# Graph attention and routed experts: foreign edges masked by rows of address bits in the select products

## The chip, the cores and the metric

One core of a Trainium2 chip runs the kernel. The metric is device time in microseconds of one execution. The engines are TensorE (PE in the profile, with its weight loads as PEld), VectorE (DVE), ScalarE (ACT), GpSimd (POOL) and SyncE (SP), which issues transfers.

## The reference, cut to what matters

Two layers over 12500 nodes with 256 features. First a graph attention layer (GATv2, 4 heads of 64) over 200000 edges sorted by target node, with 16 edge attributes and a self edge per node. Then a gate, again a graph attention (4 heads, 4 experts, 131072 edges), that picks two of four experts for each node.

```python
s = leaky_relu(x_l[src] + x_r[dst] + e_feat, 0.2)
alpha = einsum("ehc,hc->eh", s, att)            # one score per edge and head
amax = segment_max(alpha, dst)                  # largest score per target node
ex = exp(alpha - amax[dst])
out = segment_sum(ex / denom[dst] * x_l[src], dst)
```

The second layer has the same softmax over the edges of a target, with a maximum per target and head. The change is in how both loops find the maximum per target.

## The kernel before, in words

Nodes stand in 98 blocks of 128. The edges of a block are laid in tiles of 128 edges, and a loop step ("group") handles four tiles: 439 groups in the graph loop, 281 in the expert loop. The loop body is written out for eight groups and repeated. The engines run in order, each on its own list, and hand work over by semaphores. `t` is the group, `u` the next one, `b` the one before.

A record of an edge has the source node, the place of its target within its block (0 to 127, or -1 for a filler) and the attributes. From the place VectorE makes a one-hot matrix `oh` (L1063, edges by nodes), TensorE transposes it (L881) and ScalarE copies it to `ohT` (L996). ScalarE also makes `pen` from it (L997): 0 where edge and node belong together and -1e30 elsewhere, in bf16.

The maximum: VectorE splits the 16 scores of an edge (four tiles by four heads) in a high and a low bf16 half, `score_split`, 32 columns (L1101, L1102). TensorE transposes them (`score_transpose`, L915), VectorE copies the result to `scoreT` (`turn`, L1108), 32 rows by 128 edges. For each tile `penalty` (L921) writes 0 or -1e30 into a bank of four heads by 128 edges, with a product of 512 columns. Then `masked` (L928) adds the scores with four products of 128 columns, one for each head. Its stationary operand is a column of `select`, repeated 128 times, that picks and adds the two halves of one score. `tile_max` (L1113) on VectorE takes the maximum over the edges, for each node and head. There are two banks, so tile 2 waits until tile 0 has been read (semaphore `m_read`), tile 3 until tile 1 has.

The order on TensorE in a graph group: penalties 0 and 1; a wait for `scoreT`; masked 0 and 1; transposes of group t+2; penalty and masked of tile 2, then of tile 3; `linear`; `aggregate` of group t-1 for the first pair of tiles (L948); `sums` of t+2 for the first pair (L896, L898); `aggregate` for the second pair; `edge_max` (L939); `sums` for the second pair (L896, L898, L902: three products a tile); score transpose of t+1. On VectorE: the registers of the group, `shift` (L1068), `add_rows` (L1081), the maxima, `pair_max` (L1164), `scale_old` (L1125), `maximum`, `weigh` (L1088), `total` (L1096 to L1102), `add_new` (L1131), `onehots` (L1063), `turn`.

The expert loop has the same parts (`penalty` L1703, `masked` L1710, `tile_max` L1872, `edge_max` L1720, score copy L1860, `aggregate` L1729, `sums` L1690) with small sums, and a share of its groups carries a unit of hidden-layer and output products of the experts (L1575, L1586) between its own. Half of the 196 units run in the node stage ahead of it, 98 in this loop.

Before the graph loop edges are sorted into records by POOL's scatter (L551). POOL writes the records of the second graph during the first (L615), and gathers source rows in each group (L866).

## Time and profile before

| what | value |
|---|---|
| time, median of 3 runs | 13380.57 us (13359.28 to 13380.88) |
| the profiled execution, by its own time | 13373.14 us |
| its span | 13371.5 us |
| mean granted TensorE clock over the span | 0.818 |
| PE busy | 10303.7 us (77%) |
| PEld busy | 7539.7 us (56%) |
| DVE busy | 8979.0 us (67%) |
| ACT busy | 4326.9 us (32%) |
| POOL busy | 5702.7 us (43%) |

A share is of the whole span and mixes stages. A matmul counts as busy for its whole passage, so a busy PE is not one at its peak. A clock of 1.00 is 2.4 GHz, one of 0.50 is 1.2 GHz. In an answer in order of time a row begins with start and length in us, and ends with the idle time of the engine before it and what ended that. Consecutive instructions of one kind are merged (x8).

### The profile page before, as it was taken

What the parts mean: (1) busy time and instruction counts of PE and PEld (TensorE: products, weight loads), DVE (VectorE), ACT (ScalarE), POOL (GpSimd) and SP (SyncE); (2) the same over time, 40 slices, a digit from 0 to 9 for tenths busy, and PEclk for the clock granted to TensorE, in tenths of its full rate; (3) what the DMA queues carried; (4) which work ended last, traced back from release to release, by engine and by line L of the source; (5) the groups of instructions that cost most, each with busy time, mean ns of one, the idle gap of its engine ahead of it and who ended that gap; (6) DMA issues with size and microseconds to landing.
All of it is one profiled execution on the core that took longest, in us unless ns stands there. A gap on an engine that the chain in (4) does not pass through costs nothing. (4 is left out here: it accounts for less than half of the span.)

```text
span 13371.5 us, 205927 instructions
## 1 busy us (share of the span) xinstructions
PE 10303.7 (77%) x50905; PEld 7539.7 (56%) x50905; DVE 8979.0 (67%) x27212; ACT 4326.9 (32%) x13620; POOL 5702.7 (43%) x5877
## 2 busy tenths in 40 slices
PE   0000177279999999999999998888899999999993
PEld 0000033156666666666666666777677777777771
DVE  7788777277777777777777777555455545556667
ACT  0000011045555555555555554444222222221110
POOL 0477777756666666663323232000222222223332
PEclk9999966589999999999999998999766666665555
DMA  1011133122222222222222223222211100100015
GB/s 68 7 12 12 25 74 72 33 63 67 67 68 66 66 66 69 66 66 66 67 67 67 68 68 67 73 72 72 27 15 15 14 14 14 15 14 9 6 29 207
DMA packets 1019683, 680.65 MB, mean 51 GB/s; under 512 B 623675, under 2 KB 944436, under 8 KB 1018609
## 3 DMA queue, kind: packets, MB, share of 16 engines
q0 software_dynamic: 207744, 280.57, 9.9%
q1 hardware_dynamic: 688102, 274.97, 8.4%
q10 hardware_dynamic: 123274, 120.20, 2.8%
q14 instruction: 526, 4.30, 0.1%
q8 instruction: 37, 0.61, 0.0%
HBM read 523.31 MB, written 151.85 MB: 50 GB/s over the span
## 5 line engine op out<-in xcount | busy, mean ns | idle before, releaser
L866 POOL DMA_INDIRECT wide<-xl_table,rec x1756 | 1690.5, 963 | 2493.2 <-PE bank L948 1973.6
L1667 POOL DMA_INDIRECT wide<-gate_table,rec x1124 | 1123.3, 999 | 2511.8 <-PE bank L1729 1788.1
L551 POOL DMA_INDIRECT records<-staged_rec,staged_slot x1563 | 1677.6, 1073 | 504.8 <-issue 463.7
L1023 ACT ACTIVATE wide<-wide,weight 128x65 f32<-128x65 f32 x7024 | 1783.2, 341 | 14.2
L1113 DVE TENSOR_REDUCE tmax<-bank 128x4 f32<-128x512 f32 x1756 | 1151.3, 686 | 136.5 <-PE bank L928 136.2
L483 PE MATMUL bank<-arena,ones 128*128 128x98 f32 x4 | 1.5, 471 | 1576.1 <-DVE arena L410 1576.1
L896 PE MATMUL bank<-wide 128*128 128x256 f32 x3512 | 1190.6, 423 | 3.6 <-ACT attrT L998 1.4
L615 POOL DMA_INDIRECT records<-staged_rec,staged_slot x1024 | 1035.4, 1011 | 333.9 <-issue 306.4
L948 PE MATMUL bank<-wide 128*128 128x277 f32 x3512 | 1130.4, 449 | 1.7 <-ACT wide L1023 1.7
L898 PE MATMUL bank<-we_store,attrT 76*128 76x256 f32 x3512 | 1107.0, 398 | 0.0
L1872 DVE TENSOR_REDUCE tmax<-bank 128x4 f32<-128x512 f32 x1124 | 749.9, 688 | 463.7 <-PE bank L1710 370.6
L1015 ACT ACTIVATE weight<-shifted 128x16 f32<-128x16 f32 x439 | 94.9, 216 | 2634.7 <-DVE shifted L1068 2614.6
L1575 PE MATMUL bank<-arena,wide 128*128 (+1 forms) x3136 | 943.9, 467 | 0.0
L483 PEld LDWEIGHTS bank<-arena,ones 128*128 128x128 f32 x4 | 1.0, 311 | 1576.9 <-DVE arena L410 1330.8
L1575 PEld LDWEIGHTS bank<-arena,wide 128*128 128x128 f32 x3136 | 741.8, 242 | 159.4 <-issue 19.2
L921 PE MATMUL bank<-pen,ident_b 128*128 128x512 bf16 x1756 | 631.8, 401 | 207.2 <-DVE tmax L1113 207.2
L898 PEld LDWEIGHTS bank<-we_store,attrT 76*128 76x128 f32 x3512 | 719.4, 205 | 113.2
L896 PEld LDWEIGHTS bank<-wide 128*128 128x128 f32 x3512 | 670.3, 207 | 195.3 <-ACT attrT L998 70.7
L948 PEld LDWEIGHTS bank<-wide 128*128 128x128 f32 x3512 | 700.1, 210 | 129.5 <-issue 2.5
L1710 PEld LDWEIGHTS bank<-scoreT,select 32*128 32x128 bf16 x4496 | 381.7, 125 | 549.1 <-DVE scoreT L1860 344.9
L1710 PE MATMUL bank<-scoreT,select 32*128 32x128 bf16 x4496 | 585.7, 289 | 136.3 <-DVE scoreT L1860 136.0
L448 DVE TENSOR_TENSOR_SCAN arena<-arena 128x320 f32<-128x320 f32 (+4 forms) x784 | 656.4, 879 | 50.3 <-DVE arena L444 0.2
(285 smaller groups left out, 21144.6 us busy)
## 6 DMA issues: line engine op xcount, KB each, us to landing
wide<-xr_table SPq DMA_DIRECT2D x878, 128.0 KB
y_table<-wide ACTq DMA_DIRECT2D x196, 256.0 KB, 2.2
arena<-y_table SPq DMA_DIRECT2D x49, 1024.0 KB, 8.1
records<-staged_rec,staged_slot POOLq DMA_INDIRECT x2587
wide<-xl_table,rec POOLq DMA_INDIRECT x1756
wide<-adst_table SPq DMA_DIRECT2D x1124, 2.0 KB
wide<-gate_table,rec POOLq DMA_INDIRECT x1124
records<-wide SPq DMA_DIRECT2D x4, 4170.5 KB, 25.7
```

The source lines that it names most:

```text
L551: nc.gpsimd.indirect_dma_start(out=out_rows, out_offset=bass.IndirectOffsetOnAxis(ap=staged_slot[0:r, o, j:j + 1], axis=0), in_=staged_rec ...
L615: nc.gpsimd.indirect_dma_start(out=out_rows, out_offset=bass.IndirectOffsetOnAxis(ap=staged_slot[:, 0, j:j + 1], axis=0), in_=staged_rec2[ ...
L866: nc.gpsimd.indirect_dma_start(out=tab[:, o, j * g.row:j * g.row + g.width], out_offset=None, in_=xl_table, in_offset=bass.IndirectOffsetO ...
L896: nc.tensor.matmul(dst, ohT[:, o, j, :], trow[:, t.half, p * FEAT:(p + 1) * FEAT], start=True, stop=False)
L898: last = nc.tensor.matmul(dst, attrT[:, o, :], we_sb[:, j, :], start=False, stop=p not in ROWS_ON_PE)
L948: last = nc.tensor.matmul(AGG[p][:, 0:g.acc], oh[:, o, j, :], tab[:, o, j * g.row + HEADS:(j + 1) * g.row], start=(j % 2 == 0), stop=(j % ...
L1023: last = nc.scalar.activation(row, row, ACT.Copy, scale=weight[:, j * HEADS + h:j * HEADS + h + 1])
L1113: nc.vector.tensor_reduce(tmax[:, j, :], MASKED[j % 2][:, :].rearrange("p (h e) -> p h e", h=HEADS), AX.X, ALU.max).then_inc(s.m_read, 1)
L1575: last = nc.tensor.matmul(into[half][:, (c % 2) * 2 * P:(c % 2 + 1) * 2 * P].rearrange("p (t n) -> p t n", t=2), w[:, r, c * P:(c + 1) * P ...
L1667: nc.gpsimd.indirect_dma_start(out=tab2[:, o, j * g.width:(j + 1) * g.width], out_offset=None, in_=gate_table, in_offset=bass.IndirectOffs ...
L1710: last = nc.tensor.matmul(MASKED[j % 2][:, h * P:(h + 1) * P], select[:, c:c + 1].broadcast_to([2 * GROUP * HEADS, P]), scoreT[:, t.half, ...
L1872: nc.vector.tensor_reduce(tmax[:, j, :], MASKED[j % 2][:, :].rearrange("p (h e) -> p h e", h=HEADS), AX.X, ALU.max).then_inc(s.m_read, 1)
```

## The change

The place of an edge's target is written in another form: place v becomes the float 2^23 + 128 * 127 - 127 v, whose low bits differ from node to node, and a filler gets the float 2^23 + 2^14. In each group VectorE takes 15 bits of that word for each of four tiles (`bits`, an AND with a mask, 128x60 int32) and converts them into 60 more columns of `score_split` (`bit_rows`, 128x60), which so has 92 columns. The transpose and `scoreT` have 92 rows. `select` is now a matrix of 92 rows by 128 nodes for each tile and head, made once ahead of the loops: beside the two rows that add the score's halves it holds for each node and bit a large negative number where an edge's bit speaks against that node. So each select product gives the masked score by itself. The penalty products, `pen` and ScalarE's activation for it are gone, in both loops. In the graph loop the second pair's `sums` is split: tile 2 stands ahead of the score transpose, tile 3 behind it. In the expert loop VectorE has one more wait for its own work ahead of `low`. `pool_scatter2` has one more operation for each chunk of 32 columns.

```diff
+BITS = 15
 NEG = -1.0e30
 GROUP = 4
 PAIR = 2
+SPLIT = 2 * GROUP * HEADS
+ROWS = SPLIT + GROUP * BITS
+MARK = float(2 ** 23)
+OUTSIDE = float(2 ** 23 + 2 ** 14)
 NODE_EXPERTS, LOOP_EXPERTS = (0, 1), (2, 3)
 ROWS_ON_PE = (1,)
...
-        pen = sb("pen", [P, SLOTS, GROUP * P], BF16)
         attrT = sb("attrT", [GROUP * G1.words, SLOTS, P])
         sums_sb = staged_attr[:, :, :].rearrange("p o n -> p (o n)")[:, 0:GROUP * FEAT]
         score = sb("score", [P, SLOTS, GROUP * HEADS])
-        score_split = sb("score_split", [P, 2, 2 * GROUP * HEADS], BF16)
-        scoreT = sb("scoreT", [2 * GROUP * HEADS, 2, P], BF16)
-        select = sb("select", [2 * GROUP * HEADS, GROUP * HEADS], BF16)
+        score_split = sb("score_split", [P, 2, ROWS], BF16)
+        scoreT = sb("scoreT", [ROWS, 2, P], BF16)
+        select = sb("select", [ROWS, GROUP * HEADS, P], BF16)
+        bits_i = sb("bits_i", [P, GROUP, BITS], I32)
+        bit_mask = sb("bit_mask", [P, BITS], I32)
+        bit_scale = sb("bit_scale", [P, BITS])
+        bit_node = sb("bit_node", [P, 1], I32)
+        iota_v = sb("iota_v", [P, P])
         tile_base = sb("tile_base", [P, GROUP * HEADS])
         pair_max = sb("pair_max", [P, PAIR, HEADS])
-        score_hi = sb("score_hi", [P, 2, GROUP * HEADS], BF16)
-        score_lo = sb("score_lo", [P, 2, GROUP * HEADS], BF16)
         tmax = sb("tmax", [P, GROUP, HEADS])
         old_max = sb("old_max", [P, GROUP, HEADS])
         new_max = sb("new_max", [P, SLOTS, GROUP * HEADS])
...
-            def penalty(t, j):
+            def masked(t, j):
 
                 wait(pe, s.m_read, t.g * GROUP + (j - 1))
-                pj = pen[:, t.slot, j * P:(j + 1) * P]
-                nc.tensor.matmul(MASKED[j % 2][:, :].rearrange("p (h e) -> p h e", h=HEADS), ident_b[:, :],
-                                 pj.unsqueeze(1).broadcast_to([P, HEADS, P]), start=True, stop=False)
-
-            def masked(t, j):
-
                 for h in range(HEADS):
-                    c = j * HEADS + h
-                    last = nc.tensor.matmul(MASKED[j % 2][:, h * P:(h + 1) * P],
-                                            select[:, c:c + 1].broadcast_to([2 * GROUP * HEADS, P]), scoreT[:, t.half, :], start=False, stop=(h == HEADS - 1))
+                    last = nc.tensor.matmul(MASKED[j % 2][:, h * P:(h + 1) * P], select[:, j * HEADS + h, :],
+                                            scoreT[:, t.half, :], start=True, stop=True)
                 last.then_inc(s.m_psum, 1)
 
             def edge_max(t):
@@ -952,16 +993,13 @@
...
             def body(t, left):
                 start = isinstance(t.g, int) and t.g == 0
-                penalty(t, 0)
-                penalty(t, 1)
                 wait(pe, s.scoreT, t.g + 1)
                 masked(t, 0)
                 masked(t, 1)
                 if left >= 2:
                     transposes(t.near(2))
-                for j in (2, 3):
-                    penalty(t, j)
-                    masked(t, j)
+                masked(t, 2)
+                masked(t, 3)
                 if left >= 1:
                     linear(t.near(1))
                 if not start:
@@ -972,9 +1010,11 @@
                     aggregate(t.near(-1), 1)
                 edge_max(t)
                 if left >= 2:
-                    sums(t.near(2), 1)
+                    sums(t.near(2), 1, (2,))
                 if left >= 1:
                     score_transpose(t.near(1))
+                if left >= 2:
+                    sums(t.near(2), 1, (3,))
             for g0 in (0, 1):
                 transposes(step_of(g0))
                 sums(step_of(g0), 0)
@@ -994,7 +1034,6 @@
...
                 nc.scalar.copy(ohT[:, o, :, :].rearrange("p j e -> p (j e)"), OHT[:, :]).then_inc(s.ohT, 1)
-                nc.scalar.activation(pen[:, o, :], OHT[:, :], ACT.Copy, bias=NEG, scale=-NEG).then_inc(s.ohT, 1)
                 nc.scalar.copy(attrT[:, o, :], MISC[0:GROUP * G1.words, 0:P]).then_inc(s.ohT, 1)
...
+            def bits(t):
+
+                v.wait_ge(s.rec[t.rec], t.rec_uses * 16 + 16)
+                w = rec[:, t.rec, 0:GROUP * g.words].rearrange("p (j w) -> p j w", w=g.words)[:, :, 1:2]
+                n.add(nc.vector.tensor_tensor(bits_i[:, :, :], w.broadcast_to([P, GROUP, BITS]),
+                                              bit_mask[:, :].unsqueeze(1).broadcast_to([P, GROUP, BITS]), ALU.bitwise_and))
+
+            def bit_rows(t):
+
+                n.add(nc.vector.tensor_copy(score_split[:, t.half, SPLIT:ROWS], bits_i[:, :, :].rearrange("p j c -> p (j c)")))
 
...
+                bit_rows(t)
                 n.link(nc.vector.tensor_reduce(sc, sums_sb[:, :].rearrange("p (c d) -> p c d", d=DIMS), AX.X, ALU.add))
                 n.link(nc.vector.tensor_tensor(sc, sc, tile_base[:, :], ALU.add))
                 n.link(nc.vector.tensor_copy(score_split[:, t.half, 0:GROUP * HEADS], sc))
-                nc.vector.tensor_tensor(score_split[:, t.half, GROUP * HEADS:], sc, score_split[:, t.half, 0:GROUP * HEADS],
+                nc.vector.tensor_tensor(score_split[:, t.half, GROUP * HEADS:SPLIT], sc, score_split[:, t.half, 0:GROUP * HEADS],
                                         ALU.subtract).then_inc(s.split, 1)
...
                 n.add(nc.vector.tensor_tensor(pair_max[:, :, :], tm[:, :, 0, :], tm[:, :, 1, :], ALU.max))
+                if left >= 1:
+                    bits(u)
                 if not start:
                     scale_old(b, before_regs, 0)
...
                 u, b = t.near(1), t.near(-1)
+                if left >= 1:
+                    bits(u)
                 tile_max(t, (0, 1))
                 if not start:
...
                 tile_max(t, (3,))
                 if left >= 1:
                     n.wait()
+                    bit_rows(u)
                     high(u)
                 if not start:
                     weighted(b)
                 if left >= 1:
+                    n.wait()
                     low(u)
                 wait(v, s.me_psum, t.g - (SLOTS - 1))
...
+            v.wait_ge(bit_consts, 1)
+            miss = nxh[:, :, :, :].rearrange("p o t f -> p (o t f)")
+            miss_rows = miss[:, 0:GROUP * ROWS].rearrange("p (j r) -> p j r", j=GROUP)
+            bits_f, chosen = miss[:, 512:512 + BITS], miss[0:ROWS, 640:640 + GROUP * HEADS]
+            n.link(nc.vector.memset(miss_rows, 0.0))
+            n.link(nc.vector.tensor_tensor(bits_i[:, 0, :], bit_node[:, :].broadcast_to([P, BITS]), bit_mask[:, :],
+                                           ALU.bitwise_and))
+            n.link(nc.vector.tensor_copy(bits_f, bits_i[:, 0, :]))
+            n.link(nc.vector.memset(bits_f[:, BITS - 1:BITS], 2.0 ** (BITS - 1)))
+            for j in range(GROUP):
+                n.add(nc.vector.tensor_tensor(miss_rows[:, j, SPLIT + j * BITS:SPLIT + (j + 1) * BITS], bits_f,
+                                              bit_scale[:, :], ALU.mult))
+            n.link(nc.vector.tensor_tensor(chosen, ident[0:ROWS, 0:GROUP * HEADS],
+                                           ident[0:ROWS, GROUP * HEADS:2 * GROUP * HEADS], ALU.add))
+            v.sem_inc(miss_made, 1)
+            v.wait_ge(miss_T, 1)
+            for j in range(GROUP):
+                c = slice(j * HEADS, (j + 1) * HEADS)
+                n.link(nc.vector.tensor_tensor(
+                    select[:, c, :], banks[3][0:ROWS, j * P:(j + 1) * P].unsqueeze(1).broadcast_to([ROWS, HEADS, P]),
+                    chosen[:, c].unsqueeze(2).broadcast_to([ROWS, HEADS, P]), ALU.add))
             t = nh[:, :, :, :].rearrange("p o t f -> p (o t) f")
             n.link(nc.vector.tensor_tensor(t[:, 0:2, :], wlr_sb[:, :, 0:FEAT],
                                            att_linear[:, :].unsqueeze(1).broadcast_to([P, 2, FEAT]), ALU.mult))
@@ -765,6 +806,14 @@
...
+                settle(pool, s_settled)
+                nc.gpsimd.tensor_scalar(rv[:, :, 1:2].bitcast(F32), rv[:, :, 1:2].bitcast(F32),
+                                        -float(P - 1), MARK + P * (P - 1), ALU.mult, ALU.add).then_inc(staged2, 1)
+                wait(pool, staged2, k * 2)
```

## Rows read from the trace of the kernel before

**Rows 1.** Busy time by stretch: length; engines; TensorE clock; DMA share; GB/s.

```profile
2762.00:8302.00 5540.00, 5131.00 (x27974) 3752.23 (x27971) 4249.36 (x11815) 2867.36 (x10510) 2726.82 (x2860) 0.93 0.26 67
9500.00:12000.00 2500.00, 2379.30 (x11913) 1851.61 (x11911) 1261.69 (x6042) 699.72 (x1376) 730.56 (x732) 0.69 0.10 15
12000.00:13000.00 1000.00, 978.60 (x4551) 722.17 (x4550) 621.60 (x2982) 146.41 (x390) 361.62 (x360) 0.52 0.10 8
```

**Rows 2.** Waits of VectorE to 8302 us: total, times, longest.

```profile
DVE scoreT L1108 <- PE bank L915: 402.0, 438, 3.4
DVE gate_rows L2145 <- POOLq L566: 260.8, 1, 260.8
```

**Rows 3.** An ordinary graph group in time order: start, length, instruction, idle before.

```profile
6013.61 0.44 PEld L928 LDWEIGHTS bank<-scoreT,select 32*128 32x128 bf16 x8 [0.42 <-DVE scoreT L1108]
...
6016.28 1.34 DVE L1113 TENSOR_REDUCE tmax<-bank 128x4 f32<-128x512 f32 x2 [0.21 <-PE bank L928]
...
6023.18 0.17 DVE L1102 TENSOR_TENSOR score_split<-score,score_split 128x16 bf16<-128x16 f32 x1
...
6023.28 0.44 DVE L1131 TENSOR_TENSOR arena<-arena,bank 128x277 f32 x1
...
6024.52 0.09 PEld L915 LDWEIGHTS bank<-ident_b,score_split 128*32 128x32 bf16 x1 [0.33 <-issue]
...
6024.79 0.21 DVE L1108 COPY scoreT<-bank 32x128 bf16<-32x128 bf16 x1 [0.47 <-PE bank L915]
6025.22 0.44 PEld L928 LDWEIGHTS bank<-scoreT,select 32*128 32x128 bf16 x8 [0.42 <-DVE scoreT L1108]
...
6026.33 1.28 DVE L1113 TENSOR_REDUCE tmax<-bank 128x4 f32<-128x512 f32 x2
```

**Rows 4.** Instruction groups: busy, mean ns; idle time before them.

```profile
L866 POOL DMA_INDIRECT wide<-xl_table,rec x1756 | 1690.5, 963 | 2493.2 <-PE bank L948 1973.6 <-issue 492.8 <-DMA rec<-records 26.8
...
L896 PE MATMUL bank<-wide 128*128 128x256 f32 x3512 | 1190.6, 423 | 3.6 <-ACT attrT L998 1.4 <-issue 1.4
...
L1088 DVE TENSOR_TENSOR staged_attr<-staged_attr,att_sb 128x512 f32<-128x512 f32 x878 | 601.8, 685 | 9.9 <-issue 6.2 <-ACT staged_attr L1010 1.9
...
L928 PEld LDWEIGHTS bank<-scoreT,select 32*128 32x128 bf16 x7024 | 402.1, 95 | 407.2 <-issue 220.9 <-DVE scoreT L1108 186.3
...
L921 PEld LDWEIGHTS bank<-pen,ident_b 128*128 128x128 bf16 x1756 | 134.9, 97 | 407.6 <-DVE tmax L1113 327.4 <-issue 10.4
...
L1096 DVE TENSOR_TENSOR tile_base<-bank,wide 128x16 f32<-128x16 f32 x439 | 76.5, 174 | 16.7
```

**Rows 5.** A graph group at the loop's edge, in time order.

```profile
5995.11 0.44 PEld L928 LDWEIGHTS bank<-scoreT,select 32*128 32x128 bf16 x8 [0.42 <-DVE scoreT L1108]
...
5999.14 0.17 DVE L1068 TENSOR_TENSOR shifted<-score,bank 128x16 f32<-128x16 f32 x1 [4.25 <-issue]
```

**Rows 6.** Busy time by stretch, behind an edge and in a fall.

```profile
5998.00:6002.00 4.00, 2.54 (x11) 1.43 (x11) 2.17 (x5) 2.62 (x10) 2.92 (x3) 0.50 0.07 19
6028.60:6031.90 3.30, 3.30 (x9) 2.56 (x9) 2.81 (x12) 3.30 (x13) 2.69 (x3) 0.50 0.02 1
```

**Rows 7.** TensorE at the end of the group with that fall.

```profile
6038.26 0.51 PE L928 MATMUL bank<-scoreT,select 32*128 32x128 bf16 x6
```

**Rows 8.** An expert-loop group without hidden-layer work, in time order.

```profile
12617.13 0.59 PE L1703 MATMUL bank<-pen,ident_b 128*128 128x512 bf16 x1
...
12617.65 0.60 PE L1710 MATMUL bank<-scoreT,select 32*128 32x128 bf16 x4
...
12618.29 0.69 DVE L1872 TENSOR_REDUCE tmax<-bank 128x4 f32<-128x512 f32 x1 [0.64 <-PE bank L1710]
...
12619.36 0.69 DVE L1872 TENSOR_REDUCE tmax<-bank 128x4 f32<-128x512 f32 x1 [0.30 <-PE bank L1710]
```

**Rows 9.** An expert-loop group with hidden-layer work, TensorE.

```profile
10021.43 0.39 PE L1703 MATMUL bank<-pen,ident_b 128*128 128x512 bf16 x1
...
10021.76 0.39 PE L1710 MATMUL bank<-scoreT,select 32*128 32x128 bf16 x4
```

98 lines of the change are left out of this document (57 added, 41 removed).

## The prediction

> **What bounds the kernel now.** I read the page first (its span and engine shares stand in the table above), then stretches of the span, to find how long each loop lasts and at which TensorE clock [rows 1]. The profiled execution took 13373.14 us by its own time, 1.6 us more than its span and 0.06% under the median of 13380.57; every sum below starts from 13373. The graph loop is 5540 us for 439 groups of four tiles, 12.65 us a group (438 steps), and runs at 0.93 of the full TensorE clock. The expert loop has 281 groups: at first with hidden-layer work between them (clock 0.69), later without (0.52) [rows 1]. Before the graph loop POOL's scatter sets the pace; nothing of it changes but small constants, which I cost at nothing: VectorE waits 260.8 us for that scatter at its end [rows 2], and that wait hides the new fold of the select rows.
>
> Next the waits of VectorE up to the end of the graph loop [rows 2]: in that loop the one for L1108 is the longest that has TensorE at its other end. Then one ordinary group in order of time [rows 3]. VectorE and TensorE hand work to each other. An ordinary group is 11.61 us, from 6013.61 to 6025.22. In it VectorE waits at two places that this change touches: 0.47 us for the transposed scores (L1108), and 0.21 us for tile 2's products (L1113), since tile 2's penalty product runs between VectorE's release and its select products. Beside these two waits VectorE's largest idle time is its register loads. So an ordinary group is close to VectorE's own work.
>
> Two other kinds of group exist. Each eighth group (54 of them, the loop body holds eight) VectorE halts 4.25 us at the loop's edge, the clock falls to the lower level (1.2 GHz), and the group takes 18.50 us, from 5995.11 to 6013.61 [rows 3, 5, 6]. In some others the clock is 0.50 for about 3.4 us and the group takes 13.04 us [rows 6, 7]. Their number follows: 5540 less 54 x 18.50 leaves 4541 us for 384 groups, 11.83 each; 0.22 above 11.61 is 84 us, or 59 such falls at 1.43 us.
>
> **The change part by part, graph loop.** (1) Four penalty products a group leave TensorE, 512 columns each. The first two lay in the shadow of VectorE's copy. The other two stood between VectorE's read of a bank and the next select products. (2) The 16 select products stay; they feed 92 rows and no longer 32, with 128 columns as before. A weight load of 32 rows and 128 columns takes 95 ns [rows 4]; I take the same for 92 rows, since the load of the penalty product, with 128 rows and 128 columns, has a mean of 97 ns [rows 4]. (3) ScalarE loses one 128x512 activation a group. TensorE's products with a source that ScalarE prepares waited 1.4 us for it in the whole loop [rows 4], so this is worth nothing by itself. (4) One tile of sums moves behind the score transpose. It fills the 0.70 us between L915 at 6024.52 and L928 at 6025.22 [rows 3], where now the first two penalty products lie, and it lets VectorE's copy go as soon as VectorE reaches it. The 0.47 us wait disappears. (5) VectorE gets two instructions a group of 128x60 elements: the bitwise AND and its conversion.
>
> Price of (5): a 128x16 operation lasts 174 ns, a 128x512 one 685 ns, so 1.03 ns an element [rows 4]. In the queue the 16-element one costs 0.10 us (L1102 at 6023.18, L1131 at 6023.28 [rows 3]); with 44 more elements 0.145 us. Two make 0.29 us. No row shows an int32 AND of this form. Below it is bounded by nothing; above, 0.40 us each is my upper end, between the 174 and the 685 ns rows. I take 0.145, because every small VectorE row lies near the line between those two.
>
> Ordinary group: -0.47 (L1108's wait) -0.21 (L1113's wait) +0.29 = -0.39 us. What is late next is VectorE itself. TensorE is then not late: the split scores are ready at 6023.35 now, and would be at 23.35 - 0.21 + 0.29 = 23.43; transpose and six products of the moved tile (about 1.4 us) end near 24.9, and VectorE needs the first select products only after its copy, register loads, shift and addition, near 26.33 - 0.39 = 25.9 (L1113) [rows 3]. TensorE now waits in order for the split before the transpose, and the moved tile is queued behind that wait; the half microsecond of slack covers it. POOL's gathers wait for TensorE already, 1973.6 of their 2493.2 us [rows 4]: one more small POOL operation in each of 32 chunks is hidden. 384 x 0.39 = 150 us.
>
> Edge group: after the halt TensorE is the late one, at 1.2 GHz. A penalty product costs it 0.52 us at that clock (12617.13 to 12617.65, from the expert loop [rows 8]). Two make 1.04; of the 0.70 us between transpose and first select product some 0.5 goes. 1.54 x 54 = 83 us.
>
> Falls: the one shown begins 3.4 us after the first select product of its group, behind select products, transposes, penalty products and waits for VectorE [rows 6, 7]. In that stretch the penalty products go, the select products feed more rows, and a dense tile of sums is set ahead of it. Between none and all 59 falls saved (0 to 84 us), I take two thirds, 57 us. That is a choice. A half-clock stretch costs only TensorE's time; a fall that stays is priced at 1.43 us as now.
>
> The Trainium skill, "TensorE: Matmul & The Clock Gate", section "A second HAM failure mode: psum-queue depth-cycling", says that short idle spells of TensorE between groups of products make its clock go to and fro between its levels. The 4.25 us halt with the fall around it agrees [rows 5, 6]; whether it holds for waits under 1 us is open. By that rule this change, which takes filler out, would end at the time of the slow rival below.
>
> **Expert loop.** Without hidden-layer work the clock is at its lower level, and the order is: edge-max products, penalty 2 at 12617.13, select 2 at 12617.65, VectorE's maximum at 12618.29, and tile 3's maximum at 12619.36 [rows 8]. The score copy is late here because of VectorE's chain behind tile 3's maximum, so the first two penalty products are worth nothing. Select 2 moves to 17.13, its maximum to 17.77. Select 3 starts 0.53 later and is done for VectorE at about 18.3; VectorE, after 0.6 us of tile 2 and the small leaky-relu, starts it at 18.45: 0.91 us earlier. The conversion costs 0.145 on that path; the AND sits where VectorE waits anyway. 0.77 x 183 groups = 141 us. In the 98 groups with hidden-layer work (196 units, half of them in the node stage) TensorE is late throughout, and two penalty products at the full clock cost 0.33 us each (10021.43 to 10021.76) [rows 9]: 0.64 x 98 = 63 us. ScalarE's removed activation is hidden there too.
>
> Sum: 150 + 83 + 57 + 141 + 63 = 494 us; 13373 - 494 = 12879, against the median 3.7% less.
>
> **The rivals.** (a) Falls stay as they are: 57 us less gained, 12936. For it: their cause may be VectorE's waits, which partly stay. (b) VectorE's new instructions are dear, 0.40 us each: 0.51 x 384 = 196, and 0.255 x 183 = 47 in the expert loop: 12879 + 243 = 13122. For it: they sit on the engine that becomes the bound. Against: no row of that size is so slow. (c) The graph loop's ordinary groups gain nothing, because TensorE's in-order wait for the split with the moved tile behind it takes the place of the waits removed; with no fall saved either, 12879 + 150 + 57 = 13086. It decides if the split is more than about 0.5 us later than I think. (d) One fall in every ordinary group: 13373 - 437 - 84 = 12852 with no fall at all, plus 384 x 1.43 = 549: 13401, 0.15% over the median and so no difference. (e) Slower: TensorE's clock falls twice in each ordinary group, once behind the select products, which have lost the penalty products, once at the new wait before the transpose. 12852 + 768 x 1.43 = 13950. For it: the clock already falls at that first place, and the change takes four 512-column products out of it. Against: it falls there in only 59 of 384 groups now. It decides from (13373 - 12852) / 1.43 = 364 falls, about one a group.
>
> **How the numbers follow.** Forecast 0.45; (a) 0.20; (b) 0.13; (c) 0.07; (d) 0.05; (e) 0.10. All but (d) and (e) are faster by over 0.2%: 0.85; within 0.2% 0.05; slower 0.10. A difference of 0.2% is about what a measurement of this kernel can tell from none. Low end: new VectorE instructions at nothing (0.29 x 384 = 111, 0.145 x 183 = 27) and all falls gone (27): 12879 - 165 = 12714, rounded to 12710. High end: (b), 13120, which takes in (a) and (c). This leaves out (d) and (e), 0.15.
>
> **What would show it.** Right: in ordinary groups L1108's counterpart waits for nothing, the period is near 11.2 us, edge groups near 17.0, the late expert groups 10.1 instead of 10.9, the graph loop's clock at or above 0.93. Wrong: a period that is short only at the lower clock (a clock under 0.9 in the graph loop), new VectorE instructions over 0.25 us, or TensorE idle before the transpose for more than 1 us in ordinary groups.

## The result, and the profile after

The changed kernel takes 12343.82 us (median of 4, 12339.35 to 12346.81), the kernel before 13377.13 in the same comparison: a ratio of 0.923, interval 0.9214 to 0.9246. The gain is 1033 us, twice the 494 forecast, and the time lies below the range. The profiled execution took 12341.39 us, span 12339.7, mean clock 0.778. That this mean is lower than the 0.818 of the kernel before says nothing of the loops: from 500 to 1500 us, where TensorE does nothing, the granted clock reads 1.00 in the one trace and 0.50 in the other, and other executions of the kernel before had a mean of 0.764 to 0.820 at the same time.

First the stretches of the changed kernel: graph loop, expert loop with and without hidden-layer work (columns as in [rows 1]).

```profile
2740.00:7590.00 4850.00, 4376.30 (x26251) 3466.34 (x26249) 4252.91 (x12695) 2659.12 (x10055) 2762.12 (x2895) 0.96 0.30 77
8740.00:11000.00 2260.00, 1932.51 (x11159) 1746.79 (x11160) 1297.87 (x6387) 597.71 (x1190) 723.47 (x733) 0.71 0.11 16
11000.00:11990.00 990.00, 815.49 (x4544) 751.31 (x4543) 687.73 (x3381) 115.38 (x332) 383.83 (x384) 0.53 0.12 16
```

I measure each loop in the profiled execution, from its first to its last score transpose. The graph loop went from 5540 to 4849 us (691 less, 290 forecast), the expert loop from 3578 to 3252 (326 less, 204 forecast). The clock of the graph loop rose from 0.93 to 0.96.

Its instruction groups, those that answer to [rows 2, 4] and the two new ones of each loop:

```profile
L913 POOL DMA_INDIRECT wide<-xl_table,rec x1756 | 1706.1, 972 | 1764.7 <-PE bank L989 1195.7 <-issue 540.6 <-DMA rec<-records 27.2
L969 PEld LDWEIGHTS bank<-scoreT,select 92*128 92x128 bf16 x7024 | 444.3, 99 | 369.8 <-DVE tmax L1164 303.0 <-DVE scoreT L1159 1.1 <-issue 0.8
L1133 DVE TENSOR_TENSOR bits_i<-rec,bit_mask 128x60 int32<-128x60 int32 x439 | 94.3, 215 | 0.0
L1159 DVE COPY scoreT<-bank 92x128 bf16<-92x128 bf16 x439 | 94.1, 214 | 22.2 <-PE bank L963 22.1
L1138 DVE CAST score_split<-bits_i 128x60 bf16<-128x60 int32 x439 | 80.1, 182 | 0.0
L963 PEld LDWEIGHTS bank<-ident_b,score_split 128*92 128x92 bf16 x439 | 51.9, 118 | 356.9 <-DVE score_split L1153 355.4
L1903 DVE TENSOR_TENSOR bits_i<-rec,bit_mask 128x60 int32<-128x60 int32 x281 | 62.0, 221 | 92.2 <-issue 92.1
```

VectorE's 402.0 us in front of the score copy have become 22.2. TensorE now waits in their place (L963). A weight load of 92 rows lasts 99 ns, as assumed from the 95 of 32 rows.

Where an ordinary group's time went can be read on VectorE alone, from one marker to the next. The kernel before, VectorE in order of time (with the copy at 6024.79 of [rows 3]):

```profile
6014.00 0.17 DVE L1068 TENSOR_TENSOR shifted<-score,bank 128x16 f32<-128x16 f32 x1 [0.61 <-issue]
...
6017.65 0.17 DVE L1164 TENSOR_TENSOR pair_max<-tmax 128x8 f32<-128x8 f32 x1
...
6021.43 0.17 DVE L1096 TENSOR_TENSOR tile_base<-bank,wide 128x16 f32<-128x16 f32 x1
...
6025.54 0.17 DVE L1068 TENSOR_TENSOR shifted<-score,bank 128x16 f32<-128x16 f32 x1 [0.54 <-issue]
```

The changed kernel, VectorE, the same markers, copy to copy:

```profile
6008.48 0.21 DVE L1159 COPY scoreT<-bank 92x128 bf16<-92x128 bf16 x1
6008.69 0.17 DVE L1107 TENSOR_TENSOR shifted<-score,bank 128x16 f32<-128x16 f32 x1
...
6012.07 0.17 DVE L1215 TENSOR_TENSOR pair_max<-tmax 128x8 f32<-128x8 f32 x1
...
6015.84 0.17 DVE L1146 TENSOR_TENSOR tile_base<-bank,wide 128x16 f32<-128x16 f32 x1
...
6018.88 0.21 DVE L1159 COPY scoreT<-bank 92x128 bf16<-92x128 bf16 x1
```

| from, to | before | after | difference |
|---|---|---|---|
| shift, pair maximum (the four maxima) | 3.65 | 3.38 | -0.27 |
| pair maximum, tile base (holds the AND after) | 3.78 | 3.77 | -0.01 |
| tile base, score copy (holds the conversion after) | 3.36 | 3.04 | -0.32 |
| score copy, shift (the register loads lie here) | 0.75 | 0.21 | -0.54 |
| the group | 11.54 | 10.40 | -1.14 |

The last part is what the forecast left out. Before, VectorE waited 0.47 us for the transposed scores, copied them, and only then came to its register loads: 0.54 us in which nothing ran. Behind a copy that does not wait, the loads are no longer seen.

An expert group without hidden-layer work is 9.95 us, 11502.75 to 11512.70, and was 10.93 (10.1 forecast). TensorE of the changed kernel at the lower clock:

```profile
11502.75 1.90 PE L1775 MATMUL bank<-wide 128*128 128x20 f32 x8 [0.51 <-DVE wide L1920]
...
11508.65 1.81 PE L1766 MATMUL bank<-new_max,wide 128*128 128x4 f32 x8
...
11510.32 1.01 PE L1757 MATMUL bank<-scoreT,select 92*128 92x128 bf16 x8
...
11512.70 1.47 PE L1775 MATMUL bank<-wide 128*128 128x20 f32 x6 [0.51 <-DVE wide L1920]
```

### The profile page after: what moved, and what is told of

It is laid out like the page before. It is cut to its first block and busy times, and to the rows that moved or that the text cites. A ratio compares the mean times of both kernels' runs of the same rounds, so it can differ in the third digit from the quotient of the medians.

```text
span 12339.7 us, 201921 instructions
## 1 busy us (share of the span) xinstructions
PE 8853.9 (72%) x48029; PEld 7117.0 (58%) x48029; DVE 9043.3 (73%) x28665; ACT 3969.0 (32%) x12900; POOL 5720.9 (46%) x5940
## 5 line engine op out<-in xcount | busy, mean ns | idle before, releaser
L1164 DVE TENSOR_REDUCE tmax<-bank 128x4 f32<-128x512 f32 x1756 | 1093.8, 682 | 11.7 <-PE bank L969 5.8
L945 PE MATMUL bank<-we_store,attrT 76*128 76x256 f32 x3512 | 1068.4, 385 | 0.0
L989 PE MATMUL bank<-wide 128*128 128x277 f32 x3512 | 1055.9, 425 | 2.2 <-ACT wide L1062 2.2
L1629 PE MATMUL bank<-arena,wide 128*128 (+1 forms) x3136 | 881.1, 443 | 0.0
L1925 DVE TENSOR_REDUCE tmax<-bank 128x4 f32<-128x512 f32 x1124 | 747.3, 686 | 161.8 <-PE bank L1757 148.1
L1757 PE MATMUL bank<-scoreT,select 92*128 92x128 bf16 x4496 | 527.3, 290 | 411.5 <-DVE scoreT L1913 402.9
L1629 PEld LDWEIGHTS bank<-arena,wide 128*128 128x128 f32 x3136 | 706.5, 230 | 122.7
L945 PEld LDWEIGHTS bank<-we_store,attrT 76*128 76x128 f32 x3512 | 686.1, 195 | 99.9
L989 PEld LDWEIGHTS bank<-wide 128*128 128x128 f32 x3512 | 659.8, 198 | 115.8 <-issue 3.0
L969 PE MATMUL bank<-scoreT,select 92*128 92x128 bf16 x7024 | 639.8, 226 | 104.5 <-DVE tmax L1164 100.1
L1757 PEld LDWEIGHTS bank<-scoreT,select 92*128 92x128 bf16 x4496 | 434.4, 140 | 460.9 <-issue 416.2
L943 PEld LDWEIGHTS bank<-wide 128*128 128x128 f32 x3512 | 588.9, 196 | 182.2 <-ACT attrT L1037 69.4
```

The costliest lines, as they stand in the source:

```text
L943: nc.tensor.matmul(dst, ohT[:, o, j, :], trow[:, t.half, p * FEAT:(p + 1) * FEAT], start=True, stop=False)
L945: last = nc.tensor.matmul(dst, attrT[:, o, :], we_sb[:, j, :], start=False, stop=p not in ROWS_ON_PE)
L989: last = nc.tensor.matmul(AGG[p][:, 0:g.acc], oh[:, o, j, :], tab[:, o, j * g.row + HEADS:(j + 1) * g.row], start=(j % 2 == 0), stop=(j % ...
L1164: nc.vector.tensor_reduce(tmax[:, j, :], MASKED[j % 2][:, :].rearrange("p (h e) -> p h e", h=HEADS), AX.X, ALU.max).then_inc(s.m_read, 1)
L1629: last = nc.tensor.matmul(into[half][:, (c % 2) * 2 * P:(c % 2 + 1) * 2 * P].rearrange("p (t n) -> p t n", t=2), w[:, r, c * P:(c + 1) * P ...
L1757: last = nc.tensor.matmul(MASKED[j % 2][:, h * P:(h + 1) * P], select[:, j * HEADS + h, :], scoreT[:, t.half, :], start=True, stop=True)
```

## The experiments

Times are medians of 4 runs, ratios against the kernel before on the same chip; the loop columns are from the one profiled execution of each kernel, from first to last score transpose. The diffs below are shortened to the lines that matter; a + is what the experiment adds.

| kernel | us | ratio, interval | graph loop | expert loop |
|---|---|---|---|---|
| before | 13377 | 1 | 5540 | 3578 |
| after | 12344 | 0.923 (0.9214 to 0.9246) | 4849 | 3252 |
| e4, before, registers later | 12989 | 0.9711 (0.9693 to 0.9729) | 5158 | 3576 |
| e8, before, sums split | 13017 | 0.9719 (0.9703 to 0.9735) | 5192 | 3577 |
| e9, before, both orders | 13003 | 0.9712 (0.9696 to 0.9728) | 5165 | 3579 |
| e12, before, 92 rows | 12843 | 0.9597 (0.9581 to 0.9613) | 5309 | 3276 |
| e13, before, 92 rows and sums split | 12504 | 0.9345 (0.9329 to 0.936) | 4971 | 3277 |
| e1, after, sums whole | 12756 | 0.9533 (0.9516 to 0.955) | 5250 | 3255 |
| e2, after, products back, graph | 12632 | 0.9441 (0.9424 to 0.9459) | 5130 | 3255 |
| e2, after, products back, expert | 12345 | 0.9228 (0.9213 to 0.9243) | 4849 | 3254 |
| e3, after, 32 rows | 12589 | 0.941 (0.9393 to 0.9428) | 4953 | 3384 |
| e14, e3 with one repeated column | 12575 | 0.9398 (0.9382 to 0.9413) | 4941 | 3383 |
| e5, after, no bits | 12250 | 0.9157 (0.9142 to 0.9172) | 4755 | 3245 |
| e6, after, registers later | 12349 | 0.9228 (0.9213 to 0.9244) | 4837 | 3262 |
| e10, after, activation back | 12444 | 0.9295 (0.9279 to 0.931) | 4937 | 3254 |
| e7, after, body of 16, graph | 12258 | 0.9157 (0.9142 to 0.9173) | 4750 | 3267 |
| e11, after, body of 16, both | 12239 | 0.914 (0.9125 to 0.9155) | 4748 | 3247 |

**The order alone.** e1 takes the split of the sums out of the changed kernel:

```diff
-                    sums(t.near(2), 1, (2,))
+                    sums(t.near(2), 1)
                 if left >= 1:
                     score_transpose(t.near(1))
-                if left >= 2:
-                    sums(t.near(2), 1, (3,))
```

> The changed kernel, with the second pair's sums whole again ahead of the score transpose in the graph loop. Theory T (order): an ordinary graph group went from 11.54 to about 10.4 us mainly because VectorE's score copy no longer waits for the transpose, and because the register loads queued behind that copy (0.54 us of idle time before the shift, before) are then read ahead while the one-hot instruction runs. Then this kernel's ordinary group is 11.1 to 11.3 us, VectorE waits again at the score copy and again about 0.5 us before the shift in most groups, and the time is near 12343 + 384 x 0.8 = 12650. Rival P (fewer products): the gain is TensorE's four missing products, and the order is a detail: 12343 to 12400, ordinary group at most 10.5.

It costs 412 us, more than the 307 of the theory. Ordinary groups take 11.39 us on average, from score transpose to score transpose (10.47 in the changed kernel), edge groups 16.15 (15.28). Waits of VectorE in e1, 3000 to 7500 us (total, times, longest):

```profile
DVE shifted L1105 <- issue: 368.9, 373, 4.5
DVE scoreT L1157 <- PE bank L963: 209.0, 203, 2.5
```

The same line of the changed kernel, and below it that of the kernel before:

```profile
DVE shifted L1107 <- issue: 244.4, 102, 4.3
```

```profile
DVE shifted L1068 <- issue: 349.8, 354, 5.1
```

So with whole sums the register loads stand open again in nearly every group. The falls of the clock are back too. Outside the edge groups the clock records have 75 low stretches in the kernel before, 4 in the changed one and 91 in e1, counted by the group in which one begins. One of them in e1, and TensorE just ahead of it:

```profile
6058.80:6062.10 3.30, 3.30 (x11) 2.62 (x10) 2.74 (x13) 3.30 (x14) 0.00 (x0) 0.50 0.05 18
```

```profile
6057.90 0.40 PE L969 MATMUL bank<-scoreT,select 92*128 92x128 bf16 x4 [0.51 <-DVE tmax L1162]
```

That 0.51 us is TensorE's longest idle time in the 12 us before this fall. At the prediction's 1.43 us each (an estimate), 87 falls more are 124 of the 412 us.

e4 leaves the kernel before as it is and moves only VectorE's register loads of the graph loop behind the add of the rows:

```diff
-                else:
-                    r8 = register_blocks(mybir.EngineType.DVE, g, (t.g - 1) * GROUP, 2 * GROUP)
                     add_rows(u, 0)
+                else:
+                    r8 = register_blocks(mybir.EngineType.DVE, g, (t.g - 1) * GROUP, 2 * GROUP)
                 tile_max(t, range(GROUP))
```

> The kernel before, with VectorE's loads of its eight block registers moved in the graph loop's body from the head to behind the first add_rows, a 0.69 us instruction; nothing else changes. Theory T: register loads cost 0.54 us a group only because they stand behind an instruction that waits (the score copy), and are free behind a long one. Then the idle time before the shift falls to under 0.1 us in ordinary groups, the group is 0.3 to 0.5 us shorter where TensorE lets it, and the time is 13377 - 384 x 0.4 = 13220. Rival P: VectorE is not what sets the group before the change, TensorE is: within 0.3% of 13377.

388 us by this move alone, by the medians of the table: over twice the 154 of its theory, and more than 384 times the 0.54 us that it closes (207). The falls are most of the rest: one is left outside the edge groups, of 75, about 106 us at 1.43 us each (an estimate). VectorE in e4, in order of time, and in a second fence its wait over 3000 to 7500:

```profile
6011.50 0.21 DVE L1108 COPY scoreT<-bank 32x128 bf16<-32x128 bf16 x1 [0.33 <-PE bank L915]
6011.64 0.15 DVE L1068 TENSOR_TENSOR shifted<-score,bank 128x16 f32<-128x16 f32 x1
```

```profile
DVE shifted L1068 <- issue: 157.8, 48, 4.3
```

The copy still waits 0.33 us, and the shift follows 0.14 us behind it, not 0.75. The 48 waits that are left are one for each jump of the loop in that stretch. e6 makes the same move in the changed kernel:

> The changed kernel with VectorE's register loads of the graph loop moved behind the first add_rows as in run e4_registers_later, which took 395 us off the kernel before. Theory T: in the changed kernel these loads are already read ahead behind the one-hot instruction, because the score copy waits for nothing, so nothing is left to gain in ordinary groups; only where the idle time before the shift is still there (about 50 groups of 0.9 us beside the edges) something is: 12343 - 50 = 12290, and at most 0.5%. Rival: the loads still cost VectorE's time somewhere in each group: -0.3 x 384 = -115 us or more, 12220.

It gives nothing, where the theory still hoped for 50 us beside the edges: there the loads are hidden. e8 splits the sums in the kernel before, and e9 does both.

> The kernel before, penalties and 32-row select products kept, with one edit of the change alone: in the graph loop the fourth tile's sum goes behind the score transpose. Theory (the graph loop was set by the chain scores, score transpose, score copy with VectorE's register loads behind it): the copy waits shorter, part of the 0.5 us of register loads comes to lie beside work, about 13100 us (13000 to 13250). Rival (TensorE is filled by the penalties, so that an earlier transpose only moves the wait to the products): 13300 us or more.

> The kernel before with the sums split and with VectorE's register loads of the graph loop moved behind the add of the rows (12989 us by itself). Theory (both orders serve the same gap, the wait of the score copy and what is queued behind it): 12900 us (12850 to 12990), less than 140 us beyond the register loads alone. Rival (two separate gains, which add up; the split was worth 412 us when it was taken out of the changed kernel): 12600 us.

e4 alone gives 388 us, e8 alone 376 (2.81% of 13377), both together no more than one of them (0.9711, 0.9719, 0.9712). They serve the same gap. That the two would add up is refuted, although e9, at 13003 us, lies 13 us above the theory's range.

**The rows alone.** e3 lets the select products of the changed kernel read 32 of the 92 rows, so the mask is left out:

```diff
-                    last = nc.tensor.matmul(MASKED[j % 2][:, h * P:(h + 1) * P], select[:, j * HEADS + h, :],
-                                            scoreT[:, t.half, :], start=True, stop=True)
+                    last = nc.tensor.matmul(MASKED[j % 2][:, h * P:(h + 1) * P], select[0:SPLIT, j * HEADS + h, :],
+                                            scoreT[0:SPLIT, t.half, :], start=True, stop=True)
```

> The changed kernel, with select products in both loops that read only the 32 rows of the scores: the mask is left out, so maxima run over all edges of a tile and the output is not the reference's. All instructions stay, with 128x32 operands in place of 128x92. Theory R (rows): the clock's short falls vanished from the graph loop (82 groups with one before, none after beside the edges) because the select products feed 92 rows. Then the falls come back at the same place, in 60 groups or more, the low stretches behind the edges are longer than 6.8 us again, and the time is 12343 + 150 to 250. Rival O (order): they vanished since the groups have fewer waits and a tile of sums at the head; then time and clock stay within 0.3% of the changed kernel.

Fewer rows cost 245 us, 132 of them in the expert loop. The time is as the theory had it, its reason is not: the falls did not come back (5 low stretches outside the edge groups, where it asked for 60); only those behind the edges grew, from 6.8 to 8.5 us on average. Ordinary graph groups take 10.64 us in place of 10.47, edge groups 15.98 in place of 15.28. e12 does the reverse in the kernel before: penalties and order stay, the 60 new rows are zero. e13 adds the split.

```diff
-        score_split = sb("score_split", [P, 2, 2 * GROUP * HEADS], BF16)
-        scoreT = sb("scoreT", [2 * GROUP * HEADS, 2, P], BF16)
-        select = sb("select", [2 * GROUP * HEADS, GROUP * HEADS], BF16)
+        score_split = sb("score_split", [P, 2, 92], BF16)
+        scoreT = sb("scoreT", [92, 2, P], BF16)
+        select = sb("select", [92, GROUP * HEADS], BF16)
```

> The kernel before with one thing of the change alone: the score rows and the select products go over 92 rows instead of 32, the 60 new ones zero; penalties, activation and order stay. Theory (in the expert loop it is the change between operands of 32 and of 128 rows that costs, 58 times a group's products; with the penalties put back beside 92 rows its groups took 11.62 us, before 12.78): expert loop 325 us shorter, graph loop 0 to 100 us shorter, 13000 us (12900 to 13080). Rival (rows are worth only what 32 rows cost in the changed kernel, 132 us in the expert loop, and the rest of its gain came from the penalties leaving): 13200 us or more.

> The kernel before with both: 92 rows, and the fourth tile's sum behind the score transpose. Theory (two separate causes that add up, 0.9719 of the time for the order): the time of the run with 92 rows alone, less 370 us, about 12640 us (12560 to 12720); what is then left to the changed kernel is the penalties and the activation in the graph loop, less the mask's two instructions. Rival (the rows shorten the same chain in the graph loop, so that the order gives less beside them): 12800 us or more.

(The "58 times" in the first of these is a slip; nothing rests on it.) Rows that hold only zeros give some 540 us, more than the theory asked for: 302 in the expert loop (325 asked), 231 in the graph loop (0 to 100 asked). In the graph loop ordinary groups go from 11.88 to 11.52 us, 138 us in all, and no low stretch outside the edge groups is left of 75, which at 1.43 us a fall is about 107 of them (an estimate); edge groups go from 18.04 to 16.32, 93 us. With the split as well the kernel before comes to 12504, 340 less than e12, so order and rows nearly add up (376 and 340), and the changed kernel is only 160 us faster still.

Where the rows act is seen on TensorE. e12 without hidden-layer work, at the lower clock:

```profile
12100.42 0.59 PE L1702 MATMUL bank<-pen,ident_b 128*128 128x512 bf16 x1
12100.42 0.10 PEld L1709 LDWEIGHTS bank<-scoreT,select 92*128 92x128 bf16 x1
...
12100.80 0.63 PE L1709 MATMUL bank<-scoreT,select 92*128 92x128 bf16 x4
...
12101.23 0.63 PE L1702 MATMUL bank<-pen,ident_b 128*128 128x512 bf16 x1
...
12101.65 0.63 PE L1709 MATMUL bank<-scoreT,select 92*128 92x128 bf16 x4
...
12102.08 0.42 PE L1679 MATMUL bank<-ident,wide 128*128 128x128 f32 x1
```

The same place in the kernel before (its first two rows are in [rows 8], at 12617.13 and 12617.65):

```profile
12617.65 0.34 PEld L1710 LDWEIGHTS bank<-scoreT,select 32*128 32x128 bf16 x4 [0.44 <-issue]
...
12618.18 0.61 PE L1703 MATMUL bank<-pen,ident_b 128*128 128x512 bf16 x1
...
12618.72 0.60 PE L1710 MATMUL bank<-scoreT,select 32*128 32x128 bf16 x4
12619.26 1.11 PE L1680 MATMUL bank<-ident,wide 128*128 128x128 f32 x4
```

Read it from start to start. Before: 0.52, 0.53, 0.54, 0.54 us, 2.13 in all. With 92 rows: 0.38, 0.43, 0.42, 0.43, together 1.66. The products are as long as before; the steps are 0.12 us shorter (0.47 / 4). In e12 the first weight load of the select stands at the start of the penalty product, 12100.42, and runs under it. With 32 rows it stands at 12617.65, where its product begins, with 0.44 us of idle time ahead of it. At the full clock the step from penalty to select is 0.33 us with 32 rows [rows 9]; in e12's graph loop it is 0.23:

```profile
6002.20 0.39 PE L920 MATMUL bank<-pen,ident_b 128*128 128x512 bf16 x1 [0.52 <-DVE tmax L1112]
...
6002.43 0.39 PE L927 MATMUL bank<-scoreT,select 92*128 92x128 bf16 x4
```

So each change between an operand of 32 rows and one of 128 costs TensorE 0.10 to 0.12 us, and a group of the kernel before has six (ahead of and behind the select products, at three places). As an estimate, at 0.12 us over 280 groups they are 202 of the 302 us of the expert loop. In e3 a group has four, as the select products of tiles 2 and 3 follow each other: 134 us, and 132 were measured. That the sums come so near is in part luck, as the loop's two stretches show for the kernel before: 180 groups of which every second has hidden-layer work, and 70 groups behind the last such work, each from one score copy to another. First the kernel before, then e12:

```profile
9547.94:12006.33 2458.39, 2339.86 (x11701) 1820.67 (x11700) 1240.71 (x5941) 687.49 (x1350) 718.85 (x721) 0.69 0.10 15
12158.02:12918.70 760.68, 745.30 (x3431) 545.96 (x3430) 483.14 (x2311) 98.38 (x280) 281.72 (x281) 0.50 0.10 6
```

```profile
9312.13:11538.37 2226.24, 2048.57 (x11701) 1711.71 (x11700) 1224.32 (x5941) 677.16 (x1350) 718.66 (x721) 0.74 0.10 16
11673.97:12397.50 723.53, 689.53 (x3431) 558.75 (x3430) 483.62 (x2311) 98.39 (x280) 282.48 (x281) 0.50 0.09 7
```

At the same clock, 0.50, a group goes from 10.87 to 10.34 us: 0.53, less than six times 0.12. Beside the hidden-layer work it goes from 13.66 to 12.37: 1.29, and there the clock rose from 0.69 to 0.74. e3 is as uneven: against the changed kernel it costs 0.26 us a group in the one stretch and 0.56 in the other. How much of that is clock, and what else changes beside the hidden-layer products, stays open. The Trainium skill, "TensorE: Matmul & The Clock Gate", section "Step-by-step: what each phase is for", says that TensorE pulls a weight load ahead of running products where the row groups don't conflict or the load goes to the background buffer, and that the number of rows doesn't matter for the time of a load. For the load by itself the trace agrees (95 and 99 ns). The pull-ahead is seen in e12, at 12100.42, but not where an operand of 32 rows meets one of 128; there the number of rows does matter, and the measurement decides.

e14 asks whether it was the stored operand in place of one repeated column (its mask is left out as in e3):

```diff
-select[0:SPLIT, j * HEADS + h, :]
+select[0:SPLIT, j * HEADS + h, 0:1].broadcast_to([SPLIT, P])
```

> The run of the changed kernel with 32 rows (12589 us; the mask left out there as here) with one more piece of before: the select operand is one column repeated 128 times in place of 128 stored columns. Theory (form of the operand is worth nothing): 12589 us within 25. Rival (reading one column repeatedly made the weight loads dearer, and storing them is part of the gain): 12630 us or more.

It was not: 14 us from e3.

**The products alone.** Four penalty-sized products of 512 columns go back into a loop of the changed kernel, one ahead of each tile's select products, which overwrite what they write:

```diff
+                filler_product(t, 0)
+                filler_product(t, 1)
                 wait(pe, s.scoreT, t.g + 1)
                 masked(t, 0)
                 masked(t, 1)
```

> The changed kernel, with a product of 512 bf16 columns put back at each of the four places of the penalty products in the graph loop; its result is overwritten by the select products, so no output changes. Theory T: TensorE's time is partly covered, since it waits about 0.5 us for the split and 0.2 us for a maximum in each group. The two products at the head delay the first select products by 0.43 us, of slack; those of tiles 2 and 3 make VectorE wait 0.2 us. Ordinary group 10.6 to 10.8, time 12343 + 384 x 0.3 + 54 x 1.0 = 12510. Rival P: all four cost 0.85 us a group at full clock, 12343 + 384 x 0.85 + 54 x 1.7 = 12760.

> The changed kernel, with a product of 512 bf16 columns (128 rows) put back at each of the four places of the penalty products in the expert loop; overwritten by the select products. The expert loop was forecast to gain 204 us from the change and gained 326. Theory S (switches): of the 326 about 130 us came from select products no longer changing between 32 and 128 rows (run e3_rows32 lost 132 us in this loop, with 0.13 to 0.16 us at each change of rows at the lower clock), and the rest from the penalty products of tiles 2 and 3. These are back here without the change of rows: 183 x 0.85 + 98 x 0.43 = 198 us, 12540. Rival P (all gain is in the columns of the missing products, those at the head too): the whole 326 us come back, 12670.

In the graph loop they cost 281 us, 0.64 a group, about midway between theory (0.3) and rival (0.85). In the expert loop they cost 2 us, against both theories. That is a sum of two opposite parts. The same two stretches, of this run and of the changed kernel:

```profile
8833.33:11020.35 2187.02, 1999.10 (x11701) 1669.69 (x11700) 1278.85 (x6301) 587.90 (x1170) 711.25 (x721) 0.76 0.10 17
11157.17:11894.15 736.98, 689.27 (x3430) 558.83 (x3430) 506.85 (x2451) 63.48 (x210) 280.43 (x281) 0.50 0.09 7
```

```profile
8832.03:11060.80 2228.77, 1902.13 (x10980) 1719.98 (x10980) 1280.65 (x6301) 587.38 (x1170) 710.32 (x721) 0.71 0.11 16
11198.76:11897.20 698.44, 570.97 (x3150) 527.46 (x3150) 499.01 (x2451) 63.43 (x210) 280.30 (x281) 0.50 0.10 7
```

Where the clock is 0.50 in both, the products do cost: 10.53 us a group against 9.98, so 0.55. Beside the hidden-layer work TensorE has more to do with them, and yet a group takes 12.15 us against 12.38, at a granted clock of 0.76 against 0.71. Over the loop the two cancel. That the products are the cause of the higher clock isn't shown by itself; the run shows that the two came together.

**The rest.** e5 drops the AND and the conversion (the mask is left out):

> The changed kernel without VectorE's two new instructions in the loops: the bit columns of the split scores are zero throughout, so the mask is left out and the output is not the reference's. The prediction priced the pair at 0.29 us a graph group and 0.145 us an expert group. In the trace of the changed kernel the next instruction begins 0.13 us behind the start of the AND and 0.09 us behind that of the conversion: 0.22 us if VectorE sets the group. Theory V (VectorE is the bound of the ordinary graph group): -0.22 x 384 = -84 us there and about -0.1 x 281 = -28 in the expert loop: 12230. Rival: VectorE's own time is no longer what ends a group (TensorE waits only 0.4 us for the split, so TensorE is close): under 40 us, 12300 or more.

93 us faster, nearly all in the graph loop: 0.21 us a group, as its theory had it; of the 28 us that it expected in the expert loop there are 7. e10 puts ScalarE's activation back, into a buffer that nobody reads:

```diff
+                nc.scalar.activation(scrap[:, :], OHT[:, :], ACT.Copy, bias=NEG, scale=-NEG)
                 nc.scalar.copy(attrT[:, o, :], MISC[0:GROUP * G1.words, 0:P]).then_inc(s.ohT, 1)
```

> The changed kernel with ScalarE's activation of 128x512 out of PSUM put back in both loops, written to a buffer that nobody reads. The prediction's step (ScalarE gives nothing, since its results have slack): 12344 us within 30. Rival (ScalarE's copy of the turned one-hots was on the path in one of the loops): 12450 us or more.

100 us slower, close to the rival: 88 of them lie in the graph loop (4937 against 4849), none in the expert loop. In the graph loop the attributes' copy is queued behind the activation and TensorE's products wait for it. In e10, 3000 to 7500 us:

```profile
PEld bank L944 <- ACT attrT L1039: 159.8, 199, 0.9
PE bank L944 <- ACT attrT L1039: 138.3, 348, 0.4
```

The changed kernel has a PEld wait of this kind alone:

```profile
PEld bank L943 <- ACT attrT L1037: 64.9, 202, 0.4
```

e7 makes the graph loop's body 16 groups long, e11 both loops'; every second jump goes.

```diff
-    with engine.Fori(1, 1 + runs) as k:
-        for o in range(UNROLL):
-            body(Step(k, o), AHEAD)
+    with engine.Fori(0, runs // 2) as k:
+        for o in range(2 * UNROLL):
+            body(Step(k * 2 + 1, o), AHEAD)
```

> The changed kernel with the graph loop's body on TensorE, ScalarE and VectorE written out for 16 groups and no longer for 8, so 26 jumps in place of 53. Theory J (the halt of 3.8 us at the loop's edge and the low clock behind it come from the jump itself): an edge group takes 15.3 us against 10.4, so 27 edges fewer give 27 x 4.9 = 132 us: 12210. Rival C (code that is read in costs the same per instruction, wherever it is halted for): no change within 0.3%, with halts inside the body.

> The changed kernel with loop bodies of 16 groups in both loops on TensorE, ScalarE and VectorE (12258 us with the graph loop's alone). Theory (each jump halts VectorE some 3.6 us, as the 24 jumps saved in the graph loop gave 86 us; 15 more are saved in the expert loop): 12205 us (12180 to 12235). Rival (in the expert loop a jump is hidden beside the units' products): 12258 us within 20.

e7 gives 86 us, less than the 132 of its theory. The edge groups that are left take 16.82 us on average, not 15.28, and VectorE waits for select products, which it doesn't in that stretch of the changed kernel. In e7, 3000 to 7500 us:

```profile
DVE tmax L1164 <- PE bank L969: 82.2, 64, 3.2
```

e11, at 12239, is the fastest kernel here, 105 us below the changed one. Its 19 us beyond e7 lie just inside the rival's range (12258 within 20), and its interval overlaps that of e7: a gain from the expert loop's jumps isn't shown.

## Why the prediction was wrong

Direction and places were right, the size was not. By loop: ordinary graph groups, falls included, were 11.88 us on average, from score transpose to score transpose (positions 2 to 8 of the loop body), and are 10.47, so 384 x 1.41 = 541 us where 207 were forecast. Edge groups went from 18.04 to 15.28 on average, 54 x 2.76 = 149 where 83 were forecast. The expert loop gave 326 for 204. Some 16 us lie elsewhere. The steps:

- **L1108's wait, -0.47: right.** 402.0 us became 22.2. It is the split that does it: with whole sums (e1) it is back.
- **"Beside these two waits VectorE's largest idle time is its register loads": the step that failed.** The sentence named the gap and then counted it as work that stays. It is 0.54 us x 384 = 207 us, the largest part of the miss. e4 closes it by itself and gives 388 us, as the falls go with it; e6, e8 and e9 show that the split removes the same gap. An idle time marked "issue" behind a waiting instruction had to be asked the same question as the wait: is it hidden once the instruction ahead of it no longer waits?
- **L1113's wait, -0.21: right but small**; the stretch of the maxima shrank by 0.27. e2 puts all four products of the graph loop at 0.64 us a group.
- **The new instructions, +0.29: a little high.** The AND is followed after 0.13 us and stands in a place that was idle before; by the table of markers the pair costs 0.14, by e5 0.21. Rival (b) is out.
- **Falls, 57: too small.** Their saving is what is left of 541 beside 384 x 1.14 = 438, so about 103 us; the ordinary groups' mean is now 10.47, next to the 10.40 of the group shown. The prediction worked out 59 falls from the times; the clock records have 75 low stretches outside the edge groups before and 4 after, which at its 1.43 us are the same 100 us or so (an estimate). One is left in e4 and 2 in e8 (order alone, 32 rows), none in e12 (zero rows alone), and 91 in e1, where rows and missing penalties are as in the changed kernel. So the falls go without 92 rows and with the penalties in place, and they come back with the whole sums alone; what exactly sets one off stays open.
- **"I take the same for 92 rows": right for the load, wrong for the change.** The number of rows was priced only by the length of a load. e12 shows that the rows by themselves give 540 us in the kernel before, e3 that they are worth 245 in the changed one. This is the missing part of the expert loop and in part of the edges: in e12 the edge groups fall from 18.04 to 16.32.
- **ScalarE "worth nothing by itself": wrong by 88 us in the graph loop, right in the expert loop** (e10). The slack was read from a loop of 11.54 us; at 10.40 it is used up.
- **Expert loop, 204 from the products: too small, and in the main another cause.** The 98 groups with hidden-layer work gave 1.51 us each where 0.64 were forecast, the 183 others 0.97 for 0.77 (averages of groups of each kind, from score copy to score copy). e12, which keeps the penalties, has 302 of the 326 us. The penalties' columns are worth 0.55 us a group only where the clock stays at 0.50; beside hidden-layer work a group is no shorter without them (e2).
- **The slow rivals (d) and (e)** did not come about: the filler products went, TensorE got waits of its own ahead of the transpose (355.4 us), and the graph loop's clock rose from 0.93 to 0.96. The rule named beside the first fall ("TensorE: Matmul & The Clock Gate" of the Trainium skill, section "A second HAM failure mode: psum-queue depth-cycling") isn't refuted by that. It fits e1, where 91 falls stand behind idle spells of TensorE such as the 0.51 us shown; but ahead of the score transpose the changed kernel has spells of that length as well (0.51 us on average, 180.8 us in 355 waits from 3000 to 7500 us), and only 4 falls. So short spells alone don't decide it.

Put together from the side of before, by the medians of the table: 92 rows 534 us, the split 340 beyond them, and all that the change is named for, penalties and activation out and mask instructions in, the last 160 (122 in the graph loop, 24 in the expert loop). e2 and e10 price products and activation higher (288 and 100), because each is measured in a kernel in which the other gaps are closed already.

## What to carry to other kernels

A wait for a semaphore hides nothing queued behind it: before pricing a wait, look at the register loads and idle time that follow it, and try to move them behind a long instruction first; here that alone gave 3%. Keep the operands of neighbouring products at the same number of rows: padding 32 rows with zeros to 92 removed six costly changes a group and gave 4%, by estimate nearly half of the graph loop's share through falls of the clock that went with them. Price a change by parts in both kernels, before and after, since the split of the sums was worth 376, 340 or 412 us (e8, e13, e1), depending on what else stood in the way. And look at a loop by stretches of one clock: a sum of nothing hid 0.55 us a group.

## What the runs showed of the hardware

- A change between operands of 32 and 128 rows costs TensorE 0.10 us at the full clock and 0.12 at the lower one. Operands of 92 and 128 rows stand beside each other in e12 without this gap in the rows shown.
- VectorE's register loads of a group take 0.54 us when nothing hides them, and nothing when they stand behind a long instruction that is already released.
- At a jump of the graph loop VectorE halts 3.8 us in the changed kernel and 4.25 before [rows 5]. Saving every second one gave 86 us, and made those that are left dearer (edge groups of 16.82 us, not 15.28). The row of the changed kernel:

```profile
6022.87 0.17 DVE L1107 TENSOR_TENSOR shifted<-score,bank 128x16 f32<-128x16 f32 x1 [3.78 <-issue]
```

- Fewer products don't always mean less time: with four products of 512 columns a group put back beside the hidden-layer work, the granted clock was 0.76 and not 0.71, and a group took 12.15 us and not 12.38. At a clock of 0.50 the same products cost 0.55 us a group.
- The clock fell 91 times outside the edge groups in e1, with idle times of TensorE such as 0.51 us ahead of a fall, and 4 times in the changed kernel, where TensorE idles 0.51 us on average ahead of the score transpose (180.8 us, 355 times, 3000 to 7500 us).
